# A DLRM tower: table loads in two pieces, other ring depths, and lookups among the chunks of a gram tile

**Profiler page.** How to read it: one execution, slowest core, us unless ns; L and a number is a source line. 1 busy time by engine, 2 the same in 40 slices (tenths; PEclk the granted TensorE clock), 3 DMA queues, 4 the chain that set the end, 5 groups by cost and what they waited for, 6 DMA issues and landing times.

```text
span 621.9 us, 6222 instructions
## 1 busy us (share of the span) xinstructions
PE 435.4 (70%) x2200; PEld 356.8 (57%) x2200; DVE 266.5 (43%) x570; ACT 193.1 (31%) x352; POOL 284.0 (46%) x270
## 2 busy tenths in 40 slices
PE   1867274589585654989596373899979483899267
PEld 1645173577573654667485372667768373678154
DVE  4766420449173114337645120426957421423131
ACT  3454420335243300335522420033654420133002
POOL 5877756647714671453845465054651465000000
PEclk9999787799697676999989686899979797799669
DMA  5555722115345510022626521012554411000400
GB/s 160 178 188 177 215 79 80 39 56 161 120 112 171 138 53 17 26 68 91 176 76 173 165 82 42 1 34 65 162 176 117 134 49 46 1 0 1 114 25 1
DMA packets 24498, 58.60 MB, mean 94 GB/s; under 512 B 7394, under 2 KB 9442, under 8 KB 23924
## 3 DMA queue, kind: packets, MB, share of 16 engines
q1 hardware_dynamic: 15882, 40.37, 21.3%
q0 software_dynamic: 8448, 17.32, 10.5%
q10 hardware_dynamic: 138, 0.52, 0.2%
HBM read 52.63 MB, written 5.55 MB: 94 GB/s over the span
## 4 chain that ended last, share of the span: by engine, by line
PE 41%; DMA 19%; another core or an unknown queue 17%; DVE 9%; issue 8%; ACT 5%; SPq 2%; ACTq 0%
PE gram L442 17%; DMA table_raw<-in_tbl 16%; PE acc L412 4%; PE acc L413 4%; PE acc L447 4%; PE acc L449 4%; PE acc L448 4%; DVE products L512 4%; DVE onehot L639 3%; PE turned L424 3%; ACT features L523 1%; DMA row_number<-in_row_numbers 1%; DMA square<-products 1%; DVE pairs_lo L666 1%
## 5 line engine op out<-in xcount | busy, mean ns | idle before, releaser
L395 POOL DMA_INDIRECT rows<-in_tbl,index x264 | 283.3, 1073 | 240.3 <-PE turned L424 156.3
L442 PE MATMUL gram<-features 128*128 128x104 f32 x1024 | 159.5, 322 | 104.9 <-ACT features L523 35.7
L442 PEld LDWEIGHTS gram<-features 128*128 128x128 f32 x1024 | 153.8, 237 | 113.4 <-issue 64.8
L412 PE MATMUL acc<-onehot,table_hi 125*128 125x512 f32 x304 | 128.8, 424 | 51.9 <-ACT onehot L547 24.0
L512 DVE COPY products<-gram 26x208 f32<-26x208 f32 x192 | 71.1, 370 | 213.5 <-remote 100.9
L413 PE MATMUL acc<-onehot,table_lo 125*128 125x512 f32 x304 | 124.0, 408 | 0.0
L639 DVE TENSOR_SCALAR onehot<-wanted,row_number 125x512 fp32r<-125x512 int32 x266 | 110.3, 483 | 30.7 <-DMA wanted<-in_onehot_ids 9.7
L412 PEld LDWEIGHTS acc<-onehot,table_hi 125*128 125x128 f32 x304 | 59.6, 196 | 71.3 <-issue 29.6
L536 ACT CAST table_hi<-table_raw 125x1024 fp32r<-125x1024 f32 x38 | 39.9, 1050 | 110.9 <-DMA table_raw<-in_tbl 103.0
L413 PEld LDWEIGHTS acc<-onehot,table_lo 125*128 125x128 f32 x304 | 59.8, 197 | 12.3
L626 DVE TENSOR_TENSOR table_lo<-table_raw,table_hi 125x1024 fp32r<-125x1024 f32 x38 | 46.4, 1220 | 37.6 <-ACT table_hi L536 32.7
(11 more groups left out here) (38 smaller groups left out, 217.5 us busy)
## 6 DMA issues: line engine op xcount, KB each, us to landing
table_raw<-in_tbl SPq DMA_DIRECT2D x37, 500.0 KB
wanted<-in_onehot_ids SPq DMA_DIRECT2D x38, 256.0 KB
square<-products SPq DMA_DIRECT2D x16, 338.0 KB
rows<-in_tbl,index POOLq DMA_INDIRECT x264
bottom<-in_xT SPq DMA_DIRECT2D x4, 256.0 KB
w_raw<-in_w SPq DMA_DIRECT2D x1, 1024.0 KB
pairs<-square SPq DMA_DIRECT2D x4, 156.0 KB
pairs<-square SPq DMA_DIRECT2D x4, 144.0 KB
```

The source lines that it names most:

```text
L395: pool.indirect_dma_start(out=rows[:, t % ROWS_RING, f, :], out_offset=None, in_=gathered[f], in_offset=bass.IndirectOffsetOnAxis(ap=index ...
L412: pe.matmul(to, table_hi[0:ROW_PARTS, n % HIGH_RING, c, :], of, start=(c == 0), stop=False)
L442: last = pe.matmul(gram[:, n % 2, i // BANK_GROUPS, at:at + WIDE], of.rearrange("d s f -> d (s f)"), of[:, :, 1:SLOTS], start=True, stop=True)
```

**Old kernel.**

| | before |
|---|---|
| median of three runs | 628.69 us (628.33 to 635.8) |
| profiled execution, its own time | 623.72 us |
| span of the profile | 621.9 us |
| TensorE busy | 435.4 us (70%) |
| VectorE busy | 266.5 us (43%) |
| ScalarE busy | 193.1 us (31%) |
| GpSimd busy | 284.0 us (46%) |
| mean granted TensorE clock | 0.86 |
| 5 to 70 us (first nine lookups): clock, mean busy share of the DMA engines, GB/s | 0.97, 0.57, 184 |

**Computes.**

```python
e = jnp.stack([tbl_0[ids[:, 0]], ..., tbl_25[ids[:, 25]]], axis=1)
all_emb = jnp.concatenate([bottom_output[:, None, :], e], axis=1)      # 2048 x 27 x 128
gram = jnp.einsum('bfd,bgd->bfg', all_emb, all_emb)
z = gram[:, _TRIU_I, _TRIU_J]                                          # 351 pairs
h = jnp.concatenate([z.reshape(2048, -1), r_bottom_output], axis=1)
h = jnp.maximum(h @ W_top1 + b_top1, 0.0)                              # 479 -> 512
h = jnp.maximum(h @ W_top2 + b_top2, 0.0)                              # 512 -> 256
y = h @ W_top3                                                         # 256 -> 1
```

**Patch.** A table of 125 rows of partitions is loaded by two DMAs (112 and 13 partitions) in place of one. The ring of raw tables has 5 places in place of 4, the ring of high parts 2 in place of 3. VectorE splits table n+1 ahead of building the one-hot chunks of lookup n+1, where it split n+2 after them; ScalarE rounds table n+2 at lookup n, where it rounded n+3. Of the next block's 9 (or 11) lookups, 3 stay behind the third gram tile, 4 alternate with the four chunks of the fourth, and 2 (or 4) follow it.

```diff
+EVEN_PARTS = ROW_PARTS // 16 * 16
-HIGH_RING = 3
-LOW_RING = 4
+HIGH_RING = 2
+LOW_RING = 5
@@ order()
-            half = -(-LOOKUPS[b + 1] // 2)
-            between = lookups(b + 1, 0, half) if q == 2 else lookups(b + 1, half, LOOKUPS[b + 1])
+            third = LOOKUPS[b + 1] // 3
+            between = lookups(b + 1, 0, third) if q == 2 else lookups(b + 1, third + TILE_CHUNKS, LOOKUPS[b + 1])
         products = [("gram", t, j) for j in range(TILE_CHUNKS)]
+        if q == 3 and b < BLOCKS - 1:
+            among = lookups(b + 1, third, third + TILE_CHUNKS)
+            products = [step for j in range(TILE_CHUNKS) for step in (products[j], among[j])]
@@
+        def load_table(eng, n, i):
+            of = onehot_tables[i].rearrange("(p c) d -> p c d", c=CHUNKS)
+            for at in (slice(0, EVEN_PARTS), slice(EVEN_PARTS, ROW_PARTS)):
+                eng.dma_start(table_raw[at, n % LOW_RING], of[at]).then_inc(raw_landed[n % LOW_RING], 16)
@@ SyncE, load_raw
-                sp.dma_start(table_raw[0:ROW_PARTS, n % LOW_RING],
-                             onehot_tables[i].rearrange("(p c) d -> p c d", c=CHUNKS)
-                             ).then_inc(raw_landed[n % LOW_RING], 16)
+                load_table(sp, n, i)
@@ ScalarE
-                act.wait_ge(raw_landed[n % LOW_RING], landings(LOW_RING, n))
+                act.wait_ge(raw_landed[n % LOW_RING], 2 * landings(LOW_RING, n))
...
-                    if n + HIGH_RING < len(LOOKUP_STEPS):
-                        table_high_part(n + HIGH_RING)
+                    if n + 2 < len(LOOKUP_STEPS):
+                        table_high_part(n + 2)
@@ VectorE
-                    if n + 1 < len(LOOKUP_STEPS) and not follows_layers(n + 1):
-                        build(n + 1)
-                    if n + HIGH_RING - 1 < len(LOOKUP_STEPS):
-                        table_low_part(n + HIGH_RING - 1)
+                    if n + 1 < len(LOOKUP_STEPS):
+                        table_low_part(n + 1)
+                        if not follows_layers(n + 1):
+                            build(n + 1)
```

More of the change, by code:

```diff
@@ L343, in _ @@
             load_raw(3)
+            load_raw(4)
             for kind, b, i in ORDER:
@@ L581, in output @@
                 act.dma_start(out[:, b * BLOCK:(b + 1) * BLOCK], y_sb[:]).then_inc(out_landed, 16)
-            act.dma_start(table_raw[0:ROW_PARTS, 0], onehot_tables[0].rearrange("(p c) d -> p c d", c=CHUNKS)
-                          ).then_inc(raw_landed[0], 16)
+            load_table(act, 0, 0)
             table_high_part(0)
@@ L587, in _ @@
             act_chunk(0)
-            for n in range(1, HIGH_RING):
-                table_high_part(n)
+            table_high_part(1)
             for kind, x, y in ORDER:
@@ L677, in _ @@
             build(0)
-            for n in range(HIGH_RING - 1):
-                table_low_part(n)
+            table_low_part(0)
             for kind, x, y in ORDER:
```

**Estimate beforehand.** Table landing was taken to bound the lookups, then VectorE at 4.4 us a table. Gains of 16, 34, 9 and 9 us, against 15 for gathers and 6 for clock, left 47 us less: 582 us, range 562 to 605.

**After the run.** The edit saved 1.9% of the run time.

The kernel after takes 619.11 us (median of ten runs, 610.66 to 626.4), the kernel before 634.62 us beside it (ten runs, 624.55 to 638.94). The ratio is 0.981, with a 95% interval of 0.975 to 0.987: 1.9% faster, 12 us, where 47 us were forecast; whether it is more or less than 2% stays open. The ratio compares only the runs in the faster of two states that executions fall into, the medians take all ten, and so these lie 15.5 us apart.

A forecast was written before the change was run, and what follows sets the result against it.

The forecast's parts named there:

- That tables set the pace of the lookups: In stretches of lookups, landing of tables, not TensorE, sets the pace; block 0's roundings start 5.6 us apart, each awaiting its DMA.
- Block 0's lookups 16 us shorter: Block 0's lookups, about 68 us, become nine at 4.4 us plus a 12 us start, 52 us: 16 less.
- The three long waits for tables, 34 us: At the end of later blocks' lookups, waits of 18.8, 19.5 and 11.0 us shrink to about 15 together: 34 less.
- the first bursts and the alternation: First bursts lose 3 us each, 9 less; alternating lookups with gram chunks fills VectorE's gaps, 3 us per block, 9 less.
- The four gains of the sum: Block 0's lookups 16 us, three table waits 34, first bursts 9, VectorE's gaps filled by alternating with gram chunks 9.
- The gathers' price, 15 us: Next block's first-tile turns come later, so four gathers and their gaps cost about 5 us per block, 15 back.
- Its strongest way to the other side: Later gathers hold up gram tiles behind the lookups by what those gained; time stays about 622 us; within 2% had 0.04.
- Clock, 6 us: Over the kernel, a denser TensorE should lose some clock, perhaps 6 us.
- Rings and order: Five raw places and roundings two ahead: tables rounded after the block's store were requested before it; no separate size given.

**Why the prediction was wrong.**

The forecast was 582 us, between 562 and 605, for a kernel that measured 619.11 us. The direction was right, the size three to four times too large: 47 us, where the ratio of 0.981 (0.975 to 0.987) is 12 us and the medians are 15.5 us apart.

**The main cause.** While GpSimd issues its indirect gathers, what TensorE completes in the turns and gram tiles becomes known to VectorE and ScalarE up to 36 us late. The lookups became faster, and so less of GpSimd's stream of gathers runs beside the lookups, where few such waits are seen (in the kernel after none in block 0's), and more beside the gram tiles and layers, where it holds everything up: 166 us of GpSimd's busy time there, where it was 122 us. In the profile block 0's gram tile 0 starts 26 us earlier than before (51 us, not 77), and the lookups of block 1 only 5 us earlier; GpSimd is busy for 51.4 us of the stretch between them, where it was 33.7 us. With the gathers of 14 of the 16 tiles left out from both kernels, the same change takes the time from 530.84 to 464.01 us, 67 us less; with them it takes 12 to 15.5 us off. With the rows moved by plain DMAs from SyncE the kernel takes 467.01 us, and with GpSimd busy with fills for 324 us but no DMA 492.47 us. That isolates GpSimd's gathers, and neither the bytes nor a busy GpSimd. Whether it is the issuing, the gathers' own queue or their scattered addresses was not tried apart, and how they delay TensorE's completions stays open. TensorE's ends in the trace are modelled; the Trainium skill, "Perfetto Trace Analysis", section "Tensor Engine Instruction (MATMUL, LD_WEIGHTS)", says the same: the reported end is computed from the instruction's size and a delay of SBUF, and the semaphore is sent once PSUM has acknowledged the writes. So it can't be said here whether the matmuls themselves ran late or only their signals.

**That tables set the pace of the lookups: right.** One DMA of 125 partitions landed every 5.6 us in block 0, and with pieces of 112 and 13 partitions alone the roundings came 3.4 to 4.9 us apart, 19 us of the whole time less (600.89 against 619.83 us). The forecast's reason, that one DMA of 125 partitions loads few engines heavily, fits the profile: the packets of the load queue rose from 15882 to 16770 with the same 40.37 MB, and those of ScalarE's queue, which loads one table, from 138 to 162. That is 24 more for each of the 38 loads. The Trainium skill, "DMA: Bandwidth & Descriptors", section "Why a DMA increments its semaphore by 16 and not by 1", has a load run on the largest number of engines up to 16 that divides its partitions, and the last descriptor of each of these engines add one to the semaphore. By that rule 125 partitions use 5 engines and the pieces 16 and 13, which is 29 against 5 completions, 24 more; the trace agrees.

**Block 0's lookups 16 us shorter: right, but not all that block 0 gained.** The last matmul of these lookups ends at 49.5 us, where it ended at 66.6: 17 us less. VectorE sets the pace, as forecast: it is busy for 41.1 of the 46 us from 5 to 51 us, and the roundings come 3.7 to 4.6 us apart, where 4.4 us a table were forecast. But gram tile 0 starts 26 us earlier, 23 us without gathers. In the kernel before, TensorE idled for 10.6 us ahead of its first matmul at 77.31 us, since ScalarE had to round the third table of the next block first (76.04 us) and copied the last turn out behind that. The trace doesn't name what ended ScalarE's wait; without gathers it names the table's DMA, for 3.4 us until 72.67 us. In the kernel after, this copy starts at 50.98 us, and TensorE idles for 1.7 us. The forecast had seen ScalarE stand at such a rounding at the end of the later blocks only. ScalarE's timeline in the kernel before:

```profile
76.04 1.04 ACT L536 CAST table_hi<-table_raw 125x1024 fp32r<-125x1024 f32 x1 [4.89 <-issue]
76.99 0.26 ACT L523 COPY features<-turned 128x128 f32<-128x128 f32 x1
```

**The three long waits for tables, 34 us, and 18 us from the first bursts and the alternation: the waits went, the gain didn't stay.** ScalarE's waits for tables fell from 103.0 to 2.8 us; the two-piece loads alone left 31.4 us of them, and all of the change but these loads 10.4 us, so neither half is their only cure. The four gains of the sum, 16, 34, 9 and 9 us, are 68 us together, and without gathers the change measured 67 us. That is so close by luck: block 0 brought 23 us and not 16, and what followed about 46 and not 52. With gathers, what a stretch of lookups gained was gone at the start of the next block's lookups: leads of 15, 18 and 18 us at gram tiles 4, 8 and 12 are 1, 5 and 11 us at the lookups of blocks 2 and 3 and at the end.

**The gathers' price, 15 us: the step that failed.** It counted a later start of four gathers in each block, because the turns that free their places come later. What costs is not that start: GpSimd's gathers collide with whatever gram tile stands beside them, in block 0 too, whose order of steps the change left alone. There 25 gathers had been started when gram tile 0 began, where it had been 49, and each took 1.6 us in place of 1.1, so that 24 more fell behind that point. 51 to 55 us of the 67 were lost to the gathers. It could have been read before: "another core or an unknown queue" was 17% of the chain of a kernel on one core, and most of its long waits ended 1 to 3.5 us behind a run of GpSimd's gathers, VectorE's at 238.00 us behind a run that ended at 236.24 us. The forecast explained none of it. Its strongest way to the other side named the gathers behind the lookups, with a time of 622 us, and so came nearer to the result than the sum; but it had a chance of four in a hundred.

**Clock, 6 us: of the wrong origin.** A denser TensorE was to lose clock. The runs show the opposite: in block 0's lookups, with TensorE denser, the granted clock was 1.00 (5 to 51 us), where it had been 0.97 (5 to 66 us). It lost clock around idle stretches: in the stretch from gram tile 0 to the next lookups the granted clock was 0.71, with 34.3 us of matmuls, and 0.91 with 30.0 us for the same matmuls once the gathers were left out. The mean over the whole kernel fell from 0.86 to 0.844.

**Rings and order: no gain shown.** All but the two-piece loads gave 619.23 us against 619.83 us, with runs that scatter from 594.85 to 625.55, and the pieces alone did better (0.963, 0.954 to 0.973) than the whole change (0.981, 0.975 to 0.987), though not in the same session. That the later turns cost the difference was not tried alone, and the traces don't settle it: the stretches from gram tiles 4, 8 and 12 to the layers behind them take 44, 51 and 39 us in the kernel after, and 39, 40 and 32 us with the pieces alone (in the second, GpSimd is busy for 30.2 and 22.6 us), but the stretch from gram tile 0 to the next lookups takes 76 us and with the pieces alone 83.

**What to carry to other kernels.**

Before a wait is priced, ask what else runs in the time that it fills: when a stretch gets shorter, a stream that ran beside it moves to the next one, and there it may be the limit. A share of the chain that no engine of the kernel owns has to be explained before a sum is made; look which engine's run ends just before each of those waits does. Where loads of 125 partitions set a pace, try them in two, of 112 and 13: the second, small DMA gave this kernel 3.7%.

**What the runs showed of the hardware.**

- Indirect gathers of GpSimd, 0.94 us each and 1.25 us apart, made TensorE's completed turns and gram chunks known 12 to 36 us late (matmuls in the trace until 61.8 and 64.1 us, copies of them from 73.80 and 99.79 us). In the lookups of block 0, with gathers issued throughout (1.6 us each there), no such wait is seen, though with each table loaded by one DMA there are short ones, of 3.8 us at most; in those of block 1 there are two of more than 4 us for lookups, of 16.32 us until 138.18 and of 7.29 us until 168.63 us, behind runs of gathers that ended at 135.87 and 166.02. Why stretches differ is open.
- The same rows moved by SyncE's plain DMAs, 230 of 64 KB, left the kernel at 467.01 us, against 464.01 us without most of the rows, in sessions between which the kernel before differed by 20 us.
- GpSimd's fills slowed VectorE's one-hot chunks from 482 to 622 ns.
